# First attention of a transformer block: from eight pairs of heads with split keys to four sets of four heads on 32-row and 32-column strips of TensorE

### What does this kernel compute?

```python
x = x + tanh(g_xattn[0]) * L0_xattn(layernorm(x), ctx_512, ...)   # the part that is changed
x = x + tanh(g_ffn[0])   * L0_ffn(layernorm(x), ...)              # ternary weights, GELU
x = x + tanh(g_xattn[1]) * L1_xattn(layernorm(x), ctx_512, ...)   # 16 heads, latent keys
x = x + tanh(g_ffn[1])   * L1_ffn(layernorm(x), ...)              # 64 experts, top 8

def L0_xattn(q, k, v, q_norm_w, k_norm_w, w_out):                 # T = 256, 16 query heads of 16, 4 key heads
    q, k = rms_norm(q, q_norm_w), rms_norm(k, k_norm_w)
    q, k = rope(heads(q)), rope(heads(k))                         # query head h reads key head h // 4
    scores = einsum('bgnqd,bgkd->bgnqk', q, k) / sqrt(16)
    scores = where(causal, scores, -1e30)
    out = einsum('bgnqk,bgkd->bgnqd', softmax(scores), v)
    return out @ w_out.T
```

### What was edited?

The first attention is rewritten. Queries and keys are zero-padded to strips of 32 (16 used), four to the 128 partitions. A set is four heads, one of each key head; its four score products (K = 32 rows, 256 columns, float32) go to four row strips of TensorE and four PSUM banks. The mask is no longer a product: VectorE adds it while it takes each head's maximum and writes the negated masked scores to SBUF, from which ScalarE takes the exponentials. The values are now the stationary operand (32 columns to a column strip), the turned probabilities stream (128 columns), and a second run of products with strips of ones gives the sums in the same layout; so the result comes out already transposed, the two transposes, their copy and the waits for them go, and the rows of the output weights are put in the new order on the host. Ahead of each set's value products stand two bf16 products of 512 columns that nobody reads. The four early loads are in another order and on two queues, the rope constants come apart from mask and identity, the split into high and low parts goes, and the folds are spread anew: four within the sets, one after them, six (before: four) between the output product and the turn of the rounded activations.

```diff
-QH, HD, GROUPS, PARTS = 16, 16, 4, 4
-ROWS = PARTS * HD
-PAIRS = QH // 2
-VW = HD + 1
+QH, HD, GROUPS = 16, 16, 4
+SETS = QH // GROUPS
+STRIP = 2 * HD
...
-FOLDED = {"pair 2": 0, "pair 3": 1, "pair 4": 2, "pair 5": 3, "pair 6": 4, "pair 7": 5, "pair 8": 5, "pair 9": 5, "pair 10": 5, "attn": 6, "oT": 7, "norm": 11, "aT": 12, "h1": 14, "gelu": 14, "turned": 15, "y": 16}
+FOLDED = {"set 1": 0, "set 2": 1, "set 3": 2, "set 4": 4, "attn": 5, "norm": 11, "aT": 12, "h1": 14, "gelu": 14, "turned": 15,
+          "y": 16}
 POINTS = list(FOLDED)
 
-FOLD_BANKS = (3, 7)
-SPARE_BANKS = {"norm": (4, 5), "aT": (4, 5), "h1": (1, 6), "gelu": (1, 6), "turned": (1, 6)}
-WARM = {"start": 20, "attn": 3, "oT": 0, "norm": 1, "gelu": 4, "y": 5, "router": 10}
+FOLD_BANK = (7, 7, 3, 7, 3, 7, 4, 5, 3, 7, 4, 5, 6, 1, 3, 7)
+WARM = {"start": 24, "set": 2, "attn": 3, "norm": 1, "gelu": 4, "y": 5, "router": 10}
...
-        negmax, pinv = sb("negmax", [P, QH]), sb("pinv", [P, QH])
-        v_ones = sb("v_ones", [P, KT, GROUPS, VW])
+        probsT_all = sb("probsT_all", [P, 4, 2, KT, P])
+        probsT = [probsT_all[:, s] for s in range(4)]
+        set_probs = [probs_all[:, 2 * n:2 * n + 2].rearrange("p s (j t) -> p (s j) t", t=T) for n in range(2)]
+        set_probsT = [probsT_all[:, 2 * n:2 * n + 2].rearrange("p s j k t -> p (s j) k t") for n in range(2)]
+        negmax = sb("negmax", [P, QH])
...
         def _(sp):
-            sp.dma_start(ctx_sb[:], ctx.rearrange("(i p) d -> p i d", p=P)).then_inc(ctx_in, 16)
             sp.dma_start(x_sb[:], x).then_inc(x_in, 16)
-            sp.dma_start(par[:, 0:PARAMS_EARLY], params[:, 0:PARAMS_EARLY]).then_inc(par_in, 16)
-            sp.dma_start(c_sb[:, 0:CONSTS_EARLY], consts[:, 0:CONSTS_EARLY]).then_inc(c_in, 16)
+            sp.dma_start(c_sb[:, 0:CONSTS_ROPE], consts[:, 0:CONSTS_ROPE]).then_inc(rope_in, 16)
+            sp.dma_start(c_sb[:, CONSTS_ROPE:CONSTS_EARLY], consts[:, CONSTS_ROPE:CONSTS_EARLY]).then_inc(c_in, 16)
             sp.dma_start(w_raw[:, 0], w1).then_inc(w1_in, 16)
...
             g.wait_ge(ctx_in, 16)
             g.wait_ge(k_root, 1)
             own(nc.gpsimd.tensor_tensor(kn[:], ctx_sb[:], rk[:, 1:].unsqueeze(2).broadcast_to([P, KT, DC]), ALU.mult))
-            flat = lambda a: a.rearrange("p i (g d) -> p (i g) d", d=HD)
-            kn_g, ktmp_g = flat(kn[:]), flat(ktmp[:])
-            sk_g = sk0[:].rearrange("p i g d -> p (i g) d")
-            nc.gpsimd.tensor_tensor(kr[:], kn[:], ck0[:].rearrange("p i g d -> p i (g d)"), ALU.mult)
+            g.wait_ge(par_in, 16)
+            own(nc.gpsimd.tensor_tensor(kn[:], kn[:], kw, ALU.mult))
+            g.wait_ge(rope_in, 16)
+            nc.gpsimd.tensor_tensor(grouped(kr), grouped(kn), by_group(c0k), ALU.mult)
             for lo, other in ((0, hw), (hw, 0)):
-                last = nc.gpsimd.tensor_tensor(ktmp_g[:, :, lo:lo + hw], kn_g[:, :, other:other + hw],
-                                               sk_g[:, :, lo:lo + hw], ALU.mult)
+                last = nc.gpsimd.tensor_tensor(grouped(ktmp)[:, :, :, lo:lo + hw], grouped(kn)[:, :, :, other:other + hw],
+                                               by_group(s0k[:, :, lo:lo + hw]), ALU.mult)
             own(last)
-            nc.gpsimd.tensor_tensor(kr[:], kr[:], ktmp[:], ALU.add).then_inc(kr_ready, 1)
-            g.wait_ge(k_hi_ready, 1)
-            kp = k_parts[:].rearrange("p i g a d -> p (i g) a d").bitcast(F32R)
-            kg = flat(kr[:]).unsqueeze(2).broadcast_to([P, KT * GROUPS, 2, HD])
-            nc.gpsimd.tensor_tensor(kp[:, :, 2:4], kg, kp[:, :, 0:2].bitcast(F32), ALU.subtract).then_inc(k_parts_ready, 1)
-            nc.gpsimd.tensor_copy(v_ones[:, :, :, 0:HD], ctx_sb[:].rearrange("p i (g d) -> p i g d", d=HD)
-                                  ).then_inc(v_ready, 1)
+            g.wait_ge(strips_zero, 1)
+            nc.gpsimd.tensor_tensor(k_strips[:, :, :, 0:HD], grouped(kr), grouped(ktmp), ALU.add).then_inc(kr_ready, 1)
+            own(nc.gpsimd.memset(v_strips[:], 0.0))
+            own(nc.gpsimd.memset(one_strips[:], 0.0))
+            for n in range(2):
+                nc.gpsimd.tensor_copy(v_strips[:, :, n, :, n * HD:(n + 1) * HD], ctx_sb[:].rearrange("p i (g d) -> p i g d", d=HD)
+                                      ).then_inc(v_ready, 1)
+                nc.gpsimd.memset(one_strips[:, n, n * HD:(n + 1) * HD], 1.0).then_inc(v_ready, 1)
+            own(nc.gpsimd.memset(kv_r[:], 1.0))
...
+            act.dma_start(ctx_sb[:], ctx.rearrange("(i p) d -> p i d", p=P)).then_inc(ctx_in, 16)
+            act.dma_start(par[:, 0:PARAMS_EARLY], params[:, 0:PARAMS_EARLY]).then_inc(par_in, 16)
+            act.wait_ge(ones_ready, 2)
...
             act.wait_ge(kT_ready, 1)
-            act.wait_ge(keys_zero, 1)
-            for n in range(2):
-                for j in range(2):
-                    nc.scalar.copy(keys_a[j * ROWS:(j + 1) * ROWS, n, j, :], bank[4][n * ROWS:(n + 1) * ROWS, 0:T]
-                                   ).then_inc(keys_act, 1)
+            nc.scalar.copy(keysT[:], bank[4][:, 0:T]).then_inc(keysT_sb, 1)
+            act.wait_ge(qT_ready, 2)
+            nc.scalar.copy(qT[:, 2:4].rearrange("p s t -> p (s t)"), bank[6][:, 0:2 * P]).then_inc(qT_sb_act, 1)
 
             def exps(s):
-                act.wait_ge(negmax_ready, s + 1)
-                if s >= 4:
-                    act.wait_ge(pT_ready, s - 3)
-                for j in range(2):
-                    h = 2 * s + j
-                    last = nc.scalar.activation(probs[s % 4][:, j], bank[s % 3][:, j * T:(j + 1) * T], ACT.Exp,
-                                                bias=negmax[:, h:h + 1])
-                last.then_inc(exp_done, 1)
+                if s >= 2:
+                    act.wait_ge(pT_ready, 2 * (s - 1))
+                for g in range(GROUPS):
+                    at = GROUPS * s + g
+                    act.wait_ge(negmax_ready, at + 1)
+                    nc.scalar.activation(set_probs[s % 2][:, g], masked[s % 2][:, g], ACT.Exp, bias=negmax[:, at:at + 1],
+                                         scale=-1.0).then_inc(exp_done, 1)
 
             def evacuate_pT(s):
-                act.wait_ge(pT_ready, s + 1)
-                if s >= 4:
-                    act.wait_ge(pv_done, s - 3)
-                nc.scalar.copy(probsT[s % 4][:].rearrange("p j k t -> p (j k t)"), bank[5]).then_inc(pT_sb_act, 1)
-            for s in range(PAIRS + 3):
-                if s < PAIRS:
-                    exps(s)
-                if s == 0:
-                    act.wait_ge(kT_ready, 2)
-                    for j in range(2):
-                        nc.scalar.copy(keys_a[j * ROWS:(j + 1) * ROWS, 3, j, :], bank[5][ROWS:2 * ROWS, 0:T]).then_inc(keys_act, 1)
-                if s == 1:
-                    act.wait_ge(qT_ready, 2)
-                    nc.scalar.copy(qT[:, PAIRS // 2:], bank[7].rearrange("p (s t) -> p s t", t=P)).then_inc(qT_sb_act, 1)
-                if 2 <= s < PAIRS + 2 and s % 2 == 1:
-                    evacuate_pT(s - 2)
-                if s >= 3:
-                    copy_folds(f"pair {s - 1}")
-                if s in (4, 6):
-                    absolutes((s - 4) // 2)
-            copy_folds(f"pair {PAIRS + 2}")
+                act.wait_ge(pT_ready, 2 * s + 2)
+                if s >= 2:
+                    act.wait_ge(pv_done, s - 1)
+                nc.scalar.copy(set_probsT[s % 2][:, 2:4].rearrange("p g k t -> p (g k t)"), bank[5]).then_inc(pT_sb_act, 1)
+            for s in range(SETS):
+                exps(s)
+                evacuate_pT(s)
+                if s in (1, 2):
+                    absolutes(s - 1)
+                if s >= 2:
+                    copy_folds(f"set {s}")
+            copy_folds("set 4")
...
             def keep_clock(count, free_bank):
 
                 for _ in range(count):
-                    nc.tensor.matmul(free_bank, ident_bf[:], mask[:].rearrange("p j t -> p (j t)"), start=True, stop=True)
+                    nc.tensor.matmul(free_bank, filler[:, 0:P], filler[:], start=True, stop=True)
 
 
             pe.wait_ge(ones_ready, 1)
-            for _ in range(WARM["start"]):
-                nc.tensor.matmul(bank[2][:, 0:P], ones[:], ones[:], start=True, stop=True)
+            keep_clock(WARM["start"], bank[2])
             pe.wait_ge(c_in, 16)
...
+            pe.wait_ge(kr_ready, 1)
+            for i in range(KT):
+                last = nc.tensor.transpose(bank[4][:, i * P:(i + 1) * P], k_strips[:, i].rearrange("p g d -> p (g d)"), ident)
+            last.then_inc(kT_ready, 1)
+            pe.wait_ge(q_ready, 1)
+            for s in range(SETS):
+                last = nc.tensor.transpose(bank[5 + s // 2][:, s % 2 * P:(s % 2 + 1) * P],
+                                           q_strips[:, s].rearrange("p g d -> p (g d)"), ident)
+                if s % 2 == 1:
+                    last.then_inc(qT_ready, 1)
+            strip = lambda g: slice(g * STRIP, (g + 1) * STRIP)
...
```

(216 more changed lines are left out.)

90 lines of the change are left out of this document (30 added, 60 removed).

### Where does the old version spend its time?

How to read it: one execution, slowest core, us unless ns; L and a number is a source line. 1 busy time by engine, 2 the same in 40 slices (tenths; PEclk the granted TensorE clock), 3 DMA queues, 4 the chain that set the end, 5 groups by cost and what they waited for, 6 DMA issues and landing times.

```text
span 151.2 us, 2496 instructions; the slowest of 8 cores (147.8 to 151.2 us)
## 1 busy us (share of the span) xinstructions
PE 136.9 (91%) x847; PEld 108.9 (72%) x852; DVE 88.3 (58%) x211; ACT 83.9 (56%) x187; POOL 35.1 (23%) x55
## 2 busy tenths in 40 slices
PE   7906999999996977999999999999899999999992
PEld 7906578896743745788788878884678888888881
DVE  1385557942488653457374558434556787878721
ACT  3062687756579743254445242559747777676430
POOL 6084000009700000325652481059000000000000
PEclk9995599997799999999999999999999999999999
DMA  2799999999999999999972460000000000000001
GB/s 41 209 317 317 337 315 315 345 309 307 300 322 361 332 322 328 332 333 330 302 256 40 180 208 4 0 0 2 0 0 7 0 0 0 0 0 4 0 0 35
DMA packets 6332, 25.74 MB, mean 170 GB/s; under 512 B 944, under 2 KB 1456, under 8 KB 6064
## 3 DMA queue, kind: packets, MB, share of 16 engines
q1 hardware_dynamic: 6320, 25.58, 52.6%
HBM read 25.45 MB, written 0.13 MB: 169 GB/s over the span
## 4 chain that ended last, share of the span: by engine, by line
PE 77%; DVE 12%; DMA 4%; ACT 3%; issue 2%; SPq 1%; DVEq 0%
PE pair_bank L1145 15%; PE pair_bank L1170 9%; PE pair_bank L1022 8%; PE pair_bank L1081 5%; PE pair_bank L910 4%; PE pair_bank L1010 4%; DMA c_sb<-consts 4%; PE pair_bank L1041 4%; PE pair_bank L1055 3%; PE pair_bank L810 3%; PE pair_bank L1099 3%; PE pair_bank L1159 2%; PE pair_bank L1065 2%; PE pair_bank L900 2%; PE pair_bank L819 2%
## 5 line engine op out<-in xcount | busy, mean ns | idle before, releaser
L558 POOL TENSOR_TENSOR own_cos<-own_cos,partner_sin 128x384 f32<-128x384 f32 x7 | 7.0, 995 | 34.4 <-DVE partner_sin L1362 34.4
L1022 PE MATMUL pair_bank<-q_heads,query_raw 128*96 128x128 f32 (+2 forms) x80 | 13.0, 291 | 1.4 <-DVE partner_sin L1362 0.9
L1022 PEld LDWEIGHTS pair_bank<-q_heads,query_raw 128*96 128x96 f32 (+2 forms) x80 | 8.9, 146 | 5.5 <-issue 2.2
L1428 DVE TENSOR_TENSOR act_u<-silu,pair_bank 128x256 f32<-128x256 f32 x16 | 6.7, 422 | 9.2 <-ACT silu L781 9.2
L713 ACT ACTIVATE probs_all<-pair_bank,lneg 128x256 f32<-128x256 f32 x16 | 6.7, 471 | 7.3 <-DVE lneg L1370 7.3
L577 ACT ACT_TABLE_LOAD x8 | 10.3, 1283 | 0.8 <-PEq L1503 0.7
L1357 DVE TENSOR_TENSOR own_cos<-pair_bank,c_sb 128x384 f32<-128x384 f32 x8 | 4.5, 558 | 10.7 <-PE pair_bank L1022 10.7
L390 POOL TENSOR_TENSOR own_low<-own_quads,w_high 128x256 fp32r<-128x256 f32 x12 | 8.4, 725 | 8.6 <-ACT w_high L753 8.6
L781 ACT ACTIVATE silu<-pair_bank 128x256 f32<-128x256 f32 (+1 forms) x17 | 6.2, 373 | 7.5 <-PE pair_bank L1145 7.5
L791 ACT COPY actT<-pair_bank 128x256 f32<-128x256 f32 x16 | 6.0, 374 | 5.6 <-PE pair_bank L1159 5.6
L1010 PE MATMUL pair_bank<-hT,query_raw 128*128 128x128 f32 x64 | 8.5, 276 | 0.6 <-DVE hT L1344 0.6
(11 more groups left out here) (233 smaller groups left out, 350.2 us busy)
## 6 DMA issues: line engine op xcount, KB each, us to landing
fold_raw<-fold_w SPq DMA_DIRECT2D x8, 576.0 KB, 16.9
fold_raw<-experts SPq DMA_DIRECT2D x6, 768.0 KB, 18.3
query_raw<-query_w SPq DMA_DIRECT2D x8, 448.0 KB, 20.0
own_quads<-experts SPq DMA_DIRECT2D x4, 768.0 KB, 19.9
query_raw<-experts SPq DMA_DIRECT2D x4, 768.0 KB, 7.9
w_raw<-w SPq DMA_DIRECT2D x2, 1024.0 KB, 10.0
w_raw<-experts SPq DMA_DIRECT2D x2, 768.0 KB, 11.8
par<-params SPq DMA_DIRECT2D x1, 640.0 KB, 22.3
```

Of the source, the lines that this page charges most:

```text
L558: nc.gpsimd.tensor_tensor(own_cos[p % 2][:], own_cos[p % 2][:], partner_sin[p % 2][:], ALU.add).then_inc(roped, 1)
L1022: last = nc.tensor.matmul(bank[2][lo:hi, f * P:(f + 1) * P], w[:, at:at + hi - lo], q[:, j], start=True, stop=True)
L1428: own(nc.vector.tensor_tensor(act_u[n % 2][:], silu[n % 2][:], bank[n % 3][:, QI:2 * QI], ALU.mult))
```

### What were the times without the change?

| | |
|---|---|
| time, median of 2 runs | 153.75 us (152.98 to 154.51) |
| the profiled execution | 152.94 us, its span on the slowest core 151.2 us |
| spans of the eight cores | 147.8 to 151.2 us |
| mean granted TensorE clock by core | 0.966 to 1.000 |
| PE busy | 136.9 us (91% of the span) |
| PEld busy | 108.9 us (72%) |
| DVE busy | 88.3 us (58%) |
| ACT busy | 83.9 us (56%) |
| POOL busy | 35.1 us (23%) |
| DMA | 25.74 MB, queue at 52.6% of 16 engines' span |

### Faster or slower?

The edit cost 2.2% of the run time.

The changed kernel takes 156.04 us (median of 11 runs, 155.54 to 157.42) against 152.73 us of the kernel before (10 runs); the ratio is 1.0225, 95% interval 1.0189 to 1.0262. It is slower by 3.3 us; whether by more than 2% the interval leaves open.

A forecast was written before the change was run, and what follows sets the result against it. The prediction let the change act only up to the first feed-forward product at 44.87 us, the rest moving as a block. It summed 153.75 - 5.4 (head) + 0 (attention) + 1.5 (folds) = 149.85, predicting 149.8 us, range 146.0 to 153.5.

The forecast's parts named there:

- The base: Starting time of the forecast sum for the whole kernel before the change: 153.75 us.
- The head: Start to first scores: constants' transfer and query work shortened, first scores at 10.2 us instead of 15.63, 5.4 us gained.
- TensorE's work: In the attention: overlapping strips, per set 1.3 us for values, 0.6 scores, 0.9 transposes, 0.45 fillers.
- 23.8 us, nothing gained: First scores to output product: about 5.2 us a set plus 3 us of tail, equal to the 23.8 us before.
- The wait in the third set: In the attention: VectorE waits for the second set's values before normalising, then takes the fourth set's maxima; not sized separately.
- the unlikely case: Attention: TensorE's waits let the clock fall, 1.5 us more a set, about 155 us; slower by over 2% given 0.09.
- The folds: After the output product: six folds instead of four before the activations' turn, the fifth awaiting a late-copied bank; 1.5 us lost.
- The way to the other side: Attention: waits on two busy engines lower the clock; 1.5 us more a set, about 155 us; slower by over 2%: 0.09.

### Why was the prediction wrong?

The changed kernel took 156.04 us; 149.8 was forecast, with 146.0 to 153.5 as the range and a chance of 0.09 for slower by over 2%.

**Main cause.** The rewritten attention is longer, not equal: from the first scores to the output product it went from 22.2 to 28.1 us (medians of the cores), and with 2.3 us more between the output product and the turn of the rounded activations this outweighs the 4.6 us won ahead of it. Four losses make up 7.0 us, each measured by an edit that takes it away: TensorE's low clock in the first sets (with unread products in TensorE's first two waits the kernel took 153.74 us instead of 156.04, 2.3 less); the low clock behind the wait ahead of the fourth set's transposes (with that wait filled as well: 152.14, 1.6 less again); the fourth set's maxima behind other work on VectorE (moving them first gained 3.2 us, of which 1.6 are that same late low clock, since the attention at full clock fell from 24.85 to 23.2 us); and one fold that waits for its PSUM bank (another bank: 1.5 us). Without all four the kernel took 149.01 us.

**The base was 1.0 us too high.** The sum started from 153.75 us, the median of two executions; ten gave 152.73.

**The head was right on the core that was read.** The first scores were put at 10.2 us instead of 15.63, a gain of 5.4; they came at 10.17 on the slowest core. By the medians of the cores the gain is 4.6, as the kernel before starts its scores at 14.8 on the median core and 15.5 only on the core that was read.

**TensorE's work was about right.** The forecast took 1.3 us for a set's values, 0.6 for its scores and 0.9 for its transposes, from products on two column strips that overlapped. At full clock they took 1.05, 0.64 and 1.18 us. Eight instructions of 256 columns on four row strips were busy for 0.71 us, and four of 256 columns on the full height for 1.03 us, so by an estimate from busy times, whose ends are modelled, the strips give 1.03 / 4 x 8 / 0.71 = 2.9 times. The Trainium skill, "TensorE: Matmul & The Clock Gate", section "Measured speedup vs the span model", gives 3.07 times for four row strips; these rows come close to it.

**The step that failed: "23.8 us, nothing gained" in the attention.** This term was a sum at full clock, and the loss of clock was put at nothing in it. As work it was close: at full clock the attention took 24.85 us, 1.05 more than forecast. But the changed kernel did not keep its clock. TensorE waited 1.1 us for the first exponentials and 1.2 us for those of the second set, and on six of eight cores the clock fell to 0.50 in the first two sets; behind the wait ahead of the fourth set's transposes (2.7 us idle) it fell on seven. The slowest core took 28.9 us, 4.0 of them lost clock. Without that loss the kernel took 152.14 us, inside the forecast range. The 23.8 us that the sum was set against also held lost clock, on the slowest core of the kernel before. For the time of the slowest core that is the base to use, but it hides that the rewritten attention is longer as work too: 24.85 us against the 21.8 of the one core that kept full clock. The order on VectorE (1.6 us) and the unread products ahead of each set's values (1.4 us: without them the attention took 23.44 us on the core that kept full clock) are together about that difference; the kernel without both was not run. The Trainium skill, "TensorE: Matmul & The Clock Gate", section "What's actually happening", names two states, 1.2 and 2.4 GHz, and says that activity releases the throttle; the rows agree, with stretches wholly at 0.50 or 1.00.

**The wait in the third set was seen, but not sized and not followed up.** The forecast said that VectorE waits there for the second set's values. It waited 2.01 us, then spent 0.96 us on the reciprocal of 128 columns (4 heads' sums at once; the kernel before took 0.26 us for 16 columns), 0.29 on the product and 1.21 on a sum of weights before the first maximum. That this gap would also cost clock was left to the unlikely case.

**The folds: right mechanism, term too small.** 1.5 us was forecast for six folds and a bank that is copied late. The turn came 2.3 us later by the medians: 1.54 for the bank, 0.8 for the work. Behind it the next product started 0.4 us sooner, and ScalarE's sign and table load, pushed back by its copy of the last fold, cost the same 0.4 us again ahead of the Gelu; the net is 2.3.

**The way to the other side was named, and given too low a chance.** It said that TensorE's waits on two busy engines let the clock fall, with 1.5 us more a set and about 155 us, at 0.09 for slower by over 2%. Four sets at 1.5 us more would be 149.85 + 6.0 = 155.85 us by its own numbers, and that the measured 156.04 is close to it is in part luck: the clock cost 3.9 us, about 1 us a set, and the rest of what the forecast missed is work and folds. The eight unread products ahead of the sets' values did not prevent it: without them the kernel took 155.65 us, not distinguishable from 156.04.

### What carries over to other kernels?

When a pipeline is made coarser, look for the waits of the matmul engine in the new loop and price them twice: once as time, once as the clock lost behind them, core by core, since the slowest core sets the time. Put filler products where the engine waits: 18 in the waits gave 3.9 us here, while the eight in front of its work took 1.4 us of the attention at full clock. On an in-order engine put what the next set needs ahead of what the last set leaves. A comparison base has a clock too: compare work with work on cores that kept full clock, and the kernel's time on its slowest cores, with the clock that those are likely to lose.

### What did the hardware show that was not expected?

Behind waits of about a microsecond the clock fell from 2.4 to 1.2 GHz, and not on every core with the same program. In the changed kernel TensorE idled 0.39 us ahead of the first scores and 1.09 us behind them, until 11.4 to 12.3 us. On cores 1, 3, 4 and 7 the clock fell between 11.4 and 12.2 us, about when the transposes of the first set began; on cores 2 and 0 it fell at 12.8 and 13.3 us, during the second set's scores and ahead of the 1.2 us wait that follows; on cores 5 and 6 it held until 27.4 us, behind the 2.7 us wait. With nine more products in the first two waits no core lost it there. The length of one wait alone does not decide. In the kernel before, TensorE idled ahead of the transposes of queries and keys; on cores 4 and 0, where that took 3.39 and 3.64 us, the granted clock stayed at 1.00, and on the six others, with 4.06 to 5.09 us, it fell between 10.9 and 12.7 us.

The granted clock reads 1.00 from the start of the span, but the first products do not bear that out. The weight loads of the 512-column products at the start of the changed kernel (start us, us, engine, what, idle before):

```profile
1.72 0.15 PEld L807 LDWEIGHTS pair_bank<-filler 128*128 128x128 bf16 x1 [0.28 <-issue]
...
2.15 0.15 PEld L807 LDWEIGHTS pair_bank<-filler 128*128 128x128 bf16 x1 [0.28 <-issue]
...
2.57 0.15 PEld L807 LDWEIGHTS pair_bank<-filler 128*128 128x128 bf16 x1 [0.28 <-issue]
...
5.47 2.69 PEld L807 LDWEIGHTS pair_bank<-filler 128*128 128x128 bf16 x13 [0.18 <-issue]
```

They start 0.43 us apart, which is 512 columns at 1.2 GHz; from 5.47 us on 13 loads pass in 2.69 us, about 0.21 us each, which is 2.4 GHz. So these products ran at the low clock until about 5.4 us, whatever the column prints.
